# A graph kernel's prologue: order and queues of the first loads, and where the marks stand

**Profiler page.** One profiled execution on the slowest core, in us unless ns is written; L12 is line 12 of the kernel. 1 busy time (PEld: TensorE's weight loads), 2 busy tenths in 40 slices (PEclk: granted clock), 3 DMA queues, 4 the chain that ended last, 5 costly groups with the idle time before them and its releaser, 6 DMA issues. The chain is left out here.

```text
span 2730.8 us, 42461 instructions
## 1 busy us (share of the span) xinstructions
PE 1820.9 (67%) x14821; PEld 1468.1 (54%) x14822; DVE 1577.5 (58%) x4150; ACT 762.8 (28%) x1803; POOL 1531.6 (56%) x1569
## 2 busy tenths in 40 slices
PE   5977888888875777775477565565556554431598
PEld 4756777677664767665411355454444333221597
DVE  6646777766764778765571677777753222221564
ACT  3434666555431454332254000000000000000122
POOL 0017766566646777777300477777757777777000
PEclk9987999989876888877699666656556655555799
DMA  4335655555525665655275488777733333221453
GB/s 162 151 145 180 198 188 186 167 170 176 174 89 180 186 192 174 182 166 158 93 251 162 116 208 221 189 204 197 182 90 113 98 93 90 87 81 63 158 186 109
DMA packets 252494, 424.34 MB, mean 155 GB/s; under 512 B 42588, under 2 KB 178762, under 8 KB 248682
## 3 DMA queue, kind: packets, MB, share of 16 engines
q1 hardware_dynamic: 185530, 243.19, 28.6%
q0 software_dynamic: 62560, 154.65, 20.4%
q10 hardware_dynamic: 4176, 23.62, 2.2%
HBM read 285.92 MB, written 135.37 MB: 154 GB/s over the span
## 5 line engine op out<-in xcount | busy, mean ns | idle before, releaser
L2129 POOL DMA_INDIRECT stream_ring<-rel_tab,rel_idx x391 | 404.7, 1035 | 381.5 <-issue 303.3
L2650 POOL DMA_INDIRECT attend_ring<-q_tab,src_idx x391 | 371.2, 949 | 323.1 <-POOLq L279 204.2
L2129 POOL DMA_INDIRECT stream_ring<-next_tab,rel_idx x391 | 379.3, 970 | 161.0 <-issue 115.1
L2661 POOL DMA_INDIRECT messages<-attend_ring,pos x391 | 376.3, 962 | 134.8 <-issue 125.6
L2150 PE MATMUL stream_near_rows<-q_parts,stream_oht 128*128 128x128 bf16 x3294 | 322.8, 243 | 45.8 <-DVE layer_weights L2272 25.0
L2150 PEld LDWEIGHTS stream_near_rows<-q_parts,stream_oht 128*128 128x128 bf16 x3294 | 261.1, 111 | 85.1 <-issue 61.2
L2708 PE MATMUL attend_vals<-v_parts_w,attend_oht 128*128 128x128 bf16 x1647 | 178.3, 298 | 164.0 <-DVE attend_ring L2850 163.9
L2850 DVE TENSOR_TENSOR attend_ring<-attend_vals,probs_w 128x512 f32<-128x512 f32 (+1 forms) x98 | 67.6, 690 | 354.9 <-DMA messages<-attend_ring,pos 334.6
L2708 PEld LDWEIGHTS attend_vals<-v_parts_w,attend_oht 128*128 128x128 bf16 x1647 | 158.4, 139 | 209.7 <-issue 209.0
L2708 PE MATMUL attend_near_rows<-q_parts_window,attend_oht 128*128 128x128 bf16 x1647 | 196.6, 287 | 39.6 <-DVE layer_weights L2811 36.8
L2188 PE MATMUL stream_sums<-stream_ring,layer_weights 128*128 128x132 f32 x1152 | 195.2, 318 | 34.6 <-DVE stream_ring L2323 18.8
(11 more groups left out here) (327 smaller groups left out, 3655.3 us busy)
## 6 DMA issues: line engine op xcount, KB each, us to landing
messages<-zeros SPq DMA_DIRECT2D x85, 330.0 KB
finish_msgs<-messages SPq DMA_DIRECT2D x25, 1122.0 KB
edges_late_edges<-edge_attr SPq DMA_DIRECT2D x49, 512.0 KB
rel_tab<-prologue_tab SPq DMA_DIRECT2D x25, 768.0 KB, 3.2
next_tab<-layer_weights ACTq DMA_DIRECT2D x25, 768.0 KB
attend_oht<-by_node_marks SPq DMA_DIRECT2D x40, 256.0 KB
attend_oht<-by_node_marks SPq DMA_DIRECT2D x76, 128.0 KB
stream_ring<-rel_tab,rel_idx POOLq DMA_INDIRECT x391, 3.3
```

The source lines that it names most:

```text
L2129: nc.gpsimd.indirect_dma_start(out=ring[:, at_ring(t), 0:2 * D], out_offset=None, in_=tab_in, in_offset=bass.IndirectOffsetOnAxis(ap=g.rel ...
L2650: nc.gpsimd.indirect_dma_start(out=ring[:, at_ring(t), :], out_offset=None, in_=g.q_tab, in_offset=bass.IndirectOffsetOnAxis(ap=g.src_idx[ ...
L2661: nc.gpsimd.indirect_dma_start(out=g.messages, out_offset=bass.IndirectOffsetOnAxis(ap=g.pos[:, t:t + 1], axis=0), in_=sent[:, slot, t % Q ...
```

**Old kernel.**

| what | value |
|---|---|
| time, median of 3 runs | 2731.74 us (2728.34 to 2732.08) |
| the profiled execution's own time | 2732.51 us |
| its span in the profile | 2730.8 us |
| busy: PE, PE weight load, VectorE, ScalarE, GpSimd | 67%, 54%, 58%, 28%, 56% |
| mean granted TensorE clock | 0.756 of full speed |
| prologue, by the last of its table stores' issue | about the first 180 us |
| bytes moved in the span | 424.34 MB, mean 155 GB/s |

**Computes.**

```python
h = jnp.maximum(_layernorm(x, axis=-1), 0.0)            # 3125 x 128
x = x + _L0_gnn_ref(h, src, dst, node_type_3, edge_type_6, ...)
# in each of its two layers, for every node and every edge:
k = typed_linear(x, ntype, Wk).reshape(n, H, DH)         # 3 node types
q = typed_linear(x, ntype, Wq).reshape(n, H, DH)
v = typed_linear(x, ntype, Wv).reshape(n, H, DH)
kw = edge_typed(k[src], etype, W_att)                    # 6 edge types
mv = edge_typed(v[src], etype, W_msg)
a = (kw * q[dst]).sum(-1) * pri.T[etype] / np.sqrt(DH)
# softmax of a over the edges of a node, sum of att * mv, typed output, layer norm
h = jnp.maximum(_layernorm(x, axis=-1), 0.0)
x = x + _L1_gnn_ref(h, edge_index, edge_attr_128, ...)
```

**Patch.** SyncE issues the six constants first, then x in two halves, then the weights (which ScalarE issued before), then the windows and the late loads. The edge columns are loaded in two pieces: the sources (column 0) by ScalarE, counted by `consts_in`, and the other columns at the head of the windows, counted by `windows_in`; the wait for the windows now stands at VectorE's side work of block 0 as well. Ten of the 28 marks are made ahead of the wait for x and the statistics, four between the statistics and the wait for the root, and the other 14 behind the shift. The computation is the same.

```diff
--- before.py
+++ after.py
@@ -1703,6 +1703,7 @@
 
 
 LIMITS_AT = 2
+MARKS_EARLY = 10
 
 
 def prologue(nc, g, w):
@@ -1749,9 +1750,10 @@
         middle = BLOCKS // 2
         consts_sp = [(ntype[:], g.ins["ntype"]), (g.ident[:], g.ins["c_ident"]), (g.iota[:], g.ins["c_iota"]), (skip[:], g.ins["b_skip"]),
                      (aggw[:], g.ins["b_aggw"]), (g.tri[:], g.ins["c_tri"])]
-        consts_act = [(ecols[:], g.ins["edge_cols"].rearrange("p (a t) -> p a t", a=REC))]
+        edge_cols = g.ins["edge_cols"].rearrange("p (a t) -> p a t", a=REC)
+        consts_act = [(ecols[:, 0, :], edge_cols[:, 0, :])]
         weights = [(g.pri[:], g.ins["b_pri"]), (g.wtyped[:], g.ins["w_typed"]), (g.wrel[:], g.ins["w_rel"])]
-        windows = [(dst_rows[:], g.ins["dst_rows"]), (ranges[:], g.ins["c_range"].rearrange("p (a t) -> p a t", a=2)),
+        windows = [(ecols[:, 1:REC, :], edge_cols[:, 1:REC, :]), (dst_rows[:], g.ins["dst_rows"]), (ranges[:], g.ins["c_range"].rearrange("p (a t) -> p a t", a=2)),
                    (near_of[:], g.ins["dst_steps"]), (near_base[:], g.ins["c_base"]), (last[:], g.ins["dst_before"]),
                    (following[:], g.ins["dst_after"]), (w.tile_of[:], g.ins["c_tile_of"]),
                    (w.head_of[:], g.ins["c_head_of"].rearrange("r (a k) -> r a k", a=2)),
@@ -1761,10 +1763,12 @@
         with p.block() as block:
             @block.sync
             def _(sp):
+                for to, of in consts_sp:
+                    sp.dma_start(to, of).then_inc(consts_in, 16)
                 for at in (slice(0, middle), slice(middle, BLOCKS)):
                     sp.dma_start(g.xb[:, at, :], x_of[:, at, :]).then_inc(x_in, 16)
-                for to, of in consts_sp:
-                    sp.dma_start(to, of).then_inc(consts_in, 16)
+                for to, of in weights:
+                    sp.dma_start(to, of).then_inc(weights_in, 16)
                 for to, of in windows:
                     sp.dma_start(to, of).then_inc(windows_in, 16)
                 for to, of in late:
@@ -1810,6 +1814,7 @@
 
                 def side(b):
                     if b == 0:
+                        dve.wait_ge(windows_in, 16 * len(windows))
                         for a in range(REC):
                             ch.later(v.tensor_copy(g.rec[:, :, a], ecols[:, a, :]))
                         ch.later(v.tensor_copy(g.dst[:], ecols[:, 1, :]))
@@ -1871,6 +1876,11 @@
                     if 0 <= b - LIMITS_AT < K:
                         limit_group(b - LIMITS_AT)
 
+                def mark(i):
+                    wait(dve, summed, i - 1)
+                    v.tensor_tensor(oh[:, i % 2], spread(keys[:, i * CT:(i + 1) * CT], 2, BLOCKS), spread(g.iota[:, 0:BLOCKS], 1, CT),
+                                    ALU.is_equal).then_inc(marked, 1)
+
                 dve.wait_ge(consts_in, 16 * (len(consts_sp) + len(consts_act)))
                 ch.later(v.tensor_tensor(small[:, 0:1], aggw[:, 0:1], aggw[:, 1:2], ALU.max))
                 ch.later(v.memset(g.ones_bf[:], 1.0))
@@ -1892,6 +1902,8 @@
                 for t in range(TYPES):
                     ch.later(v.tensor_single_scalar(g.mask[:, t, :], ntf[:], float(t), ALU.is_equal))
                 ch.sync()
+                for i in range(MARKS_EARLY):
+                    mark(i)
                 dve.wait_ge(x_in, 32)
                 for b in range(BLOCKS):
                     v.bn_stats(parts[:, b, :], g.xb[:, b, :]).then_inc(measured, 1)
@@ -1903,17 +1915,12 @@
                 ch(v.scalar_tensor_tensor(st[:, 2, :], st[:, 1, :], D / 4, st[:, 2, :], ALU.mult, ALU.add))
                 v.tensor_scalar(st[:, 3, :], st[:, 2, :], 1.0 / D, EPS, ALU.mult, ALU.add).then_inc(var_ready, 1)
 
-                def mark(i):
-                    wait(dve, summed, i - 1)
-                    v.tensor_tensor(oh[:, i % 2], spread(keys[:, i * CT:(i + 1) * CT], 2, BLOCKS), spread(g.iota[:, 0:BLOCKS], 1, CT),
-                                    ALU.is_equal).then_inc(marked, 1)
-
-                for i in range(4):
+                for i in range(MARKS_EARLY, MARKS_EARLY + 4):
                     mark(i)
                 dve.wait_ge(std_ready, 1)
                 ch(v.reciprocal(st[:, 1, :], st[:, 4, :]))
                 v.scalar_tensor_tensor(st[:, 5, :], st[:, 0, :], -0.5, st[:, 1, :], ALU.mult, ALU.mult).then_inc(shifted, 1)
-                for i in range(4, steps):
+                for i in range(MARKS_EARLY + 4, steps):
                     mark(i)
                 mask(0)
                 dve.wait_ge(weights_in, 16 * len(weights))
@@ -2005,9 +2012,6 @@
                 s = nc.scalar
                 for to, of in consts_act:
                     act.dma_start(to, of).then_inc(consts_in, 16)
-                for to, of in weights:
-                    act.dma_start(to, of).then_inc(weights_in, 16)
-
                 def keep_turned(b):
                     wait(act, projected, b * 2)
                     act.wait_ge(turned, b + 1)
```

**Estimate beforehand.** The prediction took the kernel to be bound by its first loads where the change acts; 11.5 us earlier start less 0.5 us lost on ScalarE gave 11 us, so 2720.7 us, range 2713 to 2727.

**Effect.** The kernel needs nearly the same time, 0.45% less.

| | before | after |
|---|---|---|
| time, median of 6 runs each, in turn | 2731.91 us (2728.34 to 2735.38) | 2719.15 us (2717.12 to 2722.32) |
| the profiled execution's own time | 2732.51 us | 2717.12 us |
| its span | 2730.8 us | 2715.4 us |
| VectorE's first wait for a load ends | 18.43 us | 4.97 us |
| the first stream over the edges begins | 187.70 us | 174.63 us |

The ratio of after to before is 0.9955, 95% interval 0.9942 to 0.9968: 8.7 to 15.8 us off 2731.9, which lies clear of zero.

The account below looks back on a forecast made before the run.

Parts of the forecast that it names:

- Step 1: Kernel start: VectorE and ScalarE wait on first loads, VectorE's first real instruction at 18.56 us; prologue and stream follow serially.
- Step 2: First loads: constants wait behind 1.6 MB of x; edge columns share engines with 3 MB of weights, at about 410 GB/s.
- Step 3: VectorE's start: six issues end near 4.3 us, 0.4 MB takes 1 us, so start near 7 us, 11.5 us earlier.
- Step 4: Before the first block: x in by about 9 us, weights near 15, windows near 21; VectorE's work the same, merely reordered.
- Step 5: ScalarE before the first turned block's copy: xa 5.65 us later in order against 5.16 us slack, 0.5 us lost.
- Step 6: Later stages: lower granted clock, slower TensorE stretch or colliding transfers cost more than 11 us, giving 2738 us; slower 0.03.

**Why the time fell by 12.8 us, and where the prediction was right and wrong.**

**The main cause.** In the kernel before, VectorE did nothing until 18.43 us, because the small constants shared the DMA engines with 3 MB of weights on ScalarE's queue, and these engines took one packet of each queue in turn, the large and the small alike. From 10 to 16 us each queue moved 214 packets, the weights 2.43 MB and the constants 0.07 MB. With the weights moved into the constants' own queue, behind them, and nothing else changed, the constants' packets took from 8.4 to 9.8 us instead of from 8.4 to 17.6 us, VectorE started 7.9 us earlier and the first stream 6.5 us earlier. With the whole change but the weights put back on the other queue, VectorE started at 13.3 us instead of 5.1, and 9.3 of the 13.07 us won at the stream's opening were gone. The rest of the gain stands on this: adding one thing after another, the stream opened at 187.70 us (before), 181.23 (weights behind the constants), 180.40 (constants ahead of x too), 178.37 (only the sources waited for early), 174.63 (ten marks early too). The parts depend on each other: moving the weights is worth 6.5 us when it comes first and 9.3 us when it is what is left out. From the stream's opening on the head start was kept, 13.07 us there and 12.8 us at 1350 us, and the medians fell from 2731.91 to 2719.15 us, by 12.76.

**Step 1: the first loads bound the kernel here, and the rest follows serially.** Right. VectorE's first instruction moved from 18.56 to 5.11 us, and the stream's opening from 187.70 to 174.63 us.

**Step 2: the constants were said to wait behind 1.6 MB of x, the weights only sharing the engines with the edge columns.** This was the step that missed. That the sum did not suffer for it was luck: the change takes both x and the weights out of the constants' way. With x put back ahead of the constants and all else as changed, VectorE started at 8.96 us, only 3.85 us later; with the weights put back on the other queue it started 8.20 us later, though the constants were issued first. With nothing but the constants moved ahead of x, they still came in only at 13.9 us. Reading bytes ahead in a queue, as the prediction did, gives 1.8 MB or 4 to 5 us from 3 us on, an arrival near 8 us; had the two queues shared the rate of 410 GB/s evenly by bytes, it would be near 12 us (both estimates from the sizes and the rate). Neither accounts for 18.43 us: that the number did not fit was there to be seen.

**Step 3: VectorE was to start near 7 us, 11.5 us earlier.** Right in kind, mis-sized: it started at 5.11 us, 13.45 us earlier. The six issues took 2.78 us (0.80 to 3.58 us) and not 3.5: in the runs that issue the constants first they took 2.8 to 2.9 us, in those that issue x first 3.1 to 3.5 us. The last one was in 1.4 us after its issue ended, where the prediction left 2.7 us.

**Step 4: x by 9 us, weights near 15 us, windows near 21 us, none of them waited for.** Right in its conclusion: in the changed kernel no wait for x, weights or windows shows on VectorE. The loads came later than said. Without early marks VectorE had to wait for x, which came in at about 10.1 us; in the changed kernel the last packet of the weights ended at 18.0 us and the last of the windows near 24 us, after a start at 18 to 246 GB/s from 3 to 6 us, where the prediction had reckoned with 410. And the prediction called VectorE's work "merely reordered". Without the ten early marks the statistics waited 2.56 us for x and the stream opened 3.7 us later, 1.1 us of it an unexplained stall: the early marks are what turns an earlier start into time once x is the next thing to be late.

**Step 5: 0.5 us lost on ScalarE, as its work on x (the norm and the ReLU, `xa`) moved 5.65 us into a slack of 5.16 us.** Right in kind, too large: the ten marks took 5.37 us, `xa` ended at 31.19 us and the turned block's copy began at 31.09 us, and from VectorE's start to that copy it was 25.98 us instead of 25.89, so 0.09 us was lost. The slack was used up; an eleventh early mark would by this count put `xa` onto the path, which was not tried.

**Step 6: the case against, that a later stage with a lower granted clock or a collision of transfers takes back more than 11 us.** It did not come. The granted clock did drop from the prologue's end on, from 1.00 of full speed in 0 to 180 us to 0.86 in 180 to 860 us before, and from 0.97 to 0.87 after. The head start was 13.36 us at the first turned block and still 12.8 us at 1350 us. The granted clock over the whole span was 0.755 after and 0.756 before.

The sum was 11.5 - 0.5 = 11 us; measured 13.45 at the start, 13.36 at the first turned block, 13.07 at the stream, 12.76 in the medians. The times of the runs with a part of the change lie within 6.4 us of each other, and the intervals of their gain are some 6 to 9 us wide. So the parts are sized by their traces, one each; the times only bear out that the four kernels timed several times are faster than before. The two without the early marks and with x ahead of the constants were timed once.

**What to carry to other kernels.**

Where an early wait ends late, count the packets of each queue in the stretch before it. In this kernel a load of small rows stood against one of large rows on another queue and came in some 8 us late, even where it was issued first; large loads that are needed late then belong behind the small ones in the same queue. Then ask what is late next: here x, at 10.1 us, and work that needs only the small loads has to be moved into that gap, as far as the slack of the engine behind it goes. And put into the first wait only what the next instructions read: the sources alone in place of all edge columns brought VectorE's start 2.9 us forward.

**What the runs showed of the hardware that was not expected.**

- A queue's share of the DMA engines went by packets and not by bytes: 214 to 214 packets, 0.07 MB against 2.43 MB (kernel before, 10 to 16 us); 203 to 202, 0.05 MB against 2.29 MB (changed kernel with the weights put back, 4 to 10 us). Two queues brought no more bandwidth than one: from 10 to 16 us the rate was 417 GB/s with two queues at work (kernel before) and 429 GB/s with one (changed kernel). What the second queue changed was the order of arrival.
- TensorE's first fp32 products in the block loop took twice as long as the same ones later, and for how long this lasted differed between kernels. Two rows of the timeline of the kernel before:

```profile
44.98 1.65 PE L1951 MATMUL prologue_pk<-prologue_xt,layer_weights 128*128 128x128 f32 x6 [0.57 <-ACT prologue_xt L2014]
...
51.56 0.83 PE L1951 MATMUL prologue_pk<-prologue_xt,layer_weights 128*128 128x128 f32 x6
```

  Six matmuls of 128x128 took 1.65 us and later 0.83 us; from the first turned block's copy to the first table copy it was 7.31 us before, 7.58 us after, and 8.72 us with the weights alone moved. Before them TensorE had only the sums of the marks and the turning of the block; in the kernel before a sum took 0.94 us, and about 0.18 us of idle time lay between two. The profile's granted clock reads 1.00 of full speed in these stretches, but that is no measurement: the trace's first record of the clock begins only at 48.27 us (before), 35.50 us (after) and 43.21 us (the weights alone moved). In the traces of all eight kernels that were run this record, of full speed, begins where the matmuls become fast: in the kernel before the six at 47.70 us, which straddle it, took 1.11 us. This coincidence makes the clock the likely cause by the author's estimate, from these durations and times alone; no record of a lower level stands in these stretches, and no run shows what set the change off. The 1.4 us that the run with the weights alone moved lost again are these.
